# Hull lines as relu chains of diagonal products in PSUM, with the output add one unit later

### What is the reference?

```python
s = sigmoid(alpha)
t = max(x[:, None, :] + Wt[None, :, :], axis=-1) + bt      # 2048 x 512
z = t[:, :, None]
cvx = max(z * sl_cvx[None] + of_cvx[None], axis=-1)        # 8 lines
ccv = min(z * sl_ccv[None] + of_ccv[None], axis=-1)        # 8 lines
trop = s * cvx + (1.0 - s) * ccv
classical = gelu(x @ Wc + bc)
g = sigmoid(x @ Wg + bg)
out = (g * trop + (1.0 - g) * classical) @ Wd + bd
```

### What does the change do?

The first five lines of the convex side of each unit after the first become a chain in PSUM: TensorE multiplies `acc` by a diagonal matrix of the difference of two neighbouring slopes and adds it to the state, ScalarE puts a relu with the difference of the offsets over it, and so four times. VectorE then takes the maximum with the last three lines of that side, which GpSimd now makes. The base line of the concave side is a diagonal product too; its other seven lines are made by ScalarE, now into a ring of four tiles in SBUF, while the hull's states lie in PSUM. GpSimd makes the 24 diagonal matrices earlier in the program, while it has no other work. The add of a finished unit's product to `x` comes behind the first operation of the unit after the next gate (`add_out(u - 2)` in unit `u`). The max chain of the second tile is one step shorter on ScalarE and TensorE, and VectorE does that step. Three semaphores of an earlier stage are joined into one (`front_ps`), with the same waits; that part of the diff is left out below.

```diff
-        F1_ACT = 118
+        F1_ACT = 117
...
         row_of_x = sem("row_of_x"); max_step = sem("max_step"); merged = sem("merged")
-        line_ps = sem("line_ps"); line_used = sem("line_used"); base_ready = sem("base_ready"); rest_ready = sem("rest_ready"); 
+        rest_ready = sem("rest_ready"); diag_ready = sem("diag_ready")
+        base_ready = sem("base_ready"); base_ps = sem("base_ps"); line_made = sem("line_made"); pool_line = sem("pool_line")
+        hull_step = sem("hull_step"); hchain_ps = sem("hchain_ps"); hchain_act = sem("hchain_act")
+
+        CHAINED = 5
+        step_slope = W["b0"][:, 0:FT * (CHAINED + 1)].rearrange("p (f k) -> p f k", f=FT)
+        step_offs = W["b0"][:, FT * (CHAINED + 1):FT * 2 * CHAINED].rearrange("p (f k) -> p f k", f=FT)
+        HU = 2 * FT
+        FIRST_OPS = [(0, p) for p in range(1, 5)] + [(1, 1)] + [(0, p) for p in range(5, PP)] + [(1, p) for p in range(2, PP)]
+        UNIT_OPS = [(0, CHAINED), (0, CHAINED + 1), (1, 1), (0, CHAINED + 2)] + [(1, p) for p in range(2, PP)]
+        hull_ops = [(u, side, p) for u in range(HU) for side, p in (UNIT_OPS if u else FIRST_OPS)]
+        act_lines = [o for o in hull_ops if o[1] or not o[0]]
+        pool_lines = [o for o in hull_ops if not o[1] and o[0]]
+        STEP = {o: i + 1 for i, o in enumerate(hull_ops)}
+        SIDE_DONE = {(u, side): STEP[u, side, PP - 1] for u in range(HU) for side in range(2)}
+        CHAIN_ORDER = [(1, 0), (1, 1), (1, 2), (2, 0), (1, 3), (2, 1), (1, 4)]
+        RELU_ORDER = [(1, 0), (1, 1), (1, 2), (2, 0), (1, 3), (2, 1)]
+        for u in range(1, HU):
+            CHAIN_ORDER += [c for c in ((u + 1, 2), (u + 2, 0), (u + 1, 3), (u + 2, 1), (u + 1, 4)) if c[0] < HU]
+            RELU_ORDER += [c for c in ((u + 1, 2), (u + 2, 0), (u + 1, 3), (u + 2, 1)) if c[0] < HU]
+        CHAIN_AT = {c: i + 1 for i, c in enumerate(CHAIN_ORDER)}
+        RELU_AT = {c: i + 1 for i, c in enumerate(RELU_ORDER)}
+        LR = 4
+        line_ring = [W["w1e"][:, 0:HALF], W["w1e"][:, HALF:N], arena[:, 6 * HALF:7 * HALF],
+                     emptied[:, :, :].rearrange("p b c -> p (b c)")[:, 0:HALF]]
+        xn_flat = xn[:, :, :].rearrange("p t d -> p (t d)")
+        pool_ring = [[res[:, HALF:N], pool_max[:, 0:HALF], pool_max[:, HALF:N]], [xn_flat[:, 0:HALF], xn_flat[:, HALF:N], res[:, 0:HALF]]]
+        diag_homes = ([W["w1m"][:, k * P:(k + 1) * P] for k in range(4)] + [W["w2m"][:, k, :] for k in range(4)] +
+                      [W["win"][:, k * P:(k + 1) * P] for k in range(5)] + [W["woutT"][:, k * P:(k + 1) * P] for k in range(2)] +
+                      [W[w][:, 0:P] for w in ("W0T", "W1n", "W2n", "wlin", "wqT", "wkT", "WVu", "vbias", "blin")])
+
+        def diag(f, k):
+            return diag_homes[f * (CHAINED + 1) + k]
+
+        def hull_unit(u):
+            return u // 2, slice(u % 2 * HALF, (u % 2 + 1) * HALF)
+
+        def upper_state(u):
+            return ps[:, 2 * (u % 2):2 * (u % 2) + 2, :].rearrange("p b n -> p (b n)")
+
+        lower_state = ps[:, 4:6, :].rearrange("p b n -> p (b n)")
...
+            def diagonals():
+
+                pool.wait_ge(lines_table, 8)
+                pool.wait_ge(x_ready, 6)
+                for f in range(FT):
+                    for k in range(CHAINED + 1):
+                        i = pool.tensor_scalar(diag(f, k), ident[:], step_slope[:, f, k:k + 1], None, ALU.mult)
+                i.then_inc(diag_ready, 1)
+            diagonals()
...
 
-                def base(u):
-
-                    f, cols = u // 2, slice(u % 2 * HALF, (u % 2 + 1) * HALF)
-                    for side in range(2):
-                        pool.tensor_scalar(hull[:, u % 2, side, :], acc[:, f, cols], slope[:, side, f, 0:1], offs[:, side, f, 0:1],
-                                           ALU.mult, ALU.add).then_inc(base_ready, 1)
+                def lines(u):
+
+                    f, cols = hull_unit(u)
+                    if u == 1:
+                        pool.wait_ge(chain_act, CHAIN_STEPS - 2)
+                    else:
+                        pool.wait_ge(merged, 4)
+                    if u >= 3:
+                        pool.wait_ge(hull_step, SIDE_DONE[u - 2, 0])
+                    for k, p in enumerate(range(CHAINED, PP)):
+                        pool.tensor_scalar(pool_ring[u % 2][k], acc[:, f, cols], slope[:, 0, f, p:p + 1], offs[:, 0, f, p:p + 1],
+                                           ALU.mult, ALU.add).then_inc(pool_line, 1)
                 pool.wait_ge(lines_table, 4)
-                pool.wait_ge(base_ready, 2)
-                pool.wait_ge(chain_ps, CHAIN_STEPS)
-                pool.wait_ge(max_step, DVE_STEPS)
-                pool.wait_ge(chain_act, CHAIN_STEPS - 2)
-                base(1)
-                for u in range(2 * FT - 1):
-                    f, cols = u // 2, slice(u % 2 * HALF, (u % 2 + 1) * HALF)
+                lines(1)
+                lines(2)
+                for u in range(HU - 1):
+                    f, cols = hull_unit(u)
                     t = hull[:, u % 2, 0, :]
                     pool.wait_ge(c_read, 2 * FT + u + 1)
-                    pool.wait_ge(line_used, 2 * (PP - 1) * (u + 1))
+                    pool.wait_ge(hull_step, max(SIDE_DONE[u, 0], SIDE_DONE[u, 1]))
                     then(pool.tensor_tensor(t, t, hull[:, u % 2, 1, :], ALU.add))
                     then(pool.tensor_tensor(t, t, CL[f][:, cols], ALU.subtract))
                     then(pool.tensor_tensor(t, t, G[f][:, cols], ALU.mult))
                     pool.tensor_tensor(acc[:, f, cols], t, CL[f][:, cols], ALU.add).then_inc(fused_ready, 1)
-                    if u >= BASE_ACT - 2 and u + 2 < 2 * FT:
-                        pool.wait_ge(fused_ready, u + 1)
...
-                for u in range(2 * FT):
+                pe.wait_ge(chain_act, CHAIN_STEPS - 2)
+                pe.wait_ge(diag_ready, 1)
+
+                def line(out, u, k, start):
+
+                    f, cols = hull_unit(u)
+                    for b in range(2):
+                        m = mm(out[:, b * BLK:(b + 1) * BLK], diag(f, k), acc[:, f, cols][:, b * BLK:(b + 1) * BLK],
+                               start=start, stop=True, skip_group_check=True)
+                    return m
+
+                def base(u):
+
+                    if u:
+                        pe.wait_ge(hull_step, SIDE_DONE[u - 1, 1])
+                    if u >= HU - 2:
+                        pe.wait_ge(merged, 4)
+                    line(lower_state, u, CHAINED, True).then_inc(base_ps, 1)
+
+                def upper(u, k):
+
+                    if u >= HU:
+                        return
+                    if k:
+                        pe.wait_ge(hchain_act, RELU_AT[u, k - 1])
+                    else:
+                        if u >= 2:
+                            pe.wait_ge(hull_step, SIDE_DONE[u - 2, 0])
+                        if u >= HU - 2:
+                            pe.wait_ge(merged, 4)
+                    line(upper_state(u), u, k, k == 0).then_inc(hchain_ps, 1)
+                base(0)
+                pe.wait_ge(merged, 2)
+                upper(1, 0)
+                upper(1, 1)
+                upper(1, 2)
+                upper(2, 0)
+                gate(0)
+                upper(1, 3)
+                upper(2, 1)
+                upper(1, 4)
+                for u in range(1, HU):
+                    base(u)
+                    upper(u + 1, 2)
                     gate(u)
-                    if u:
-                        down(u - 1)
-                down(2 * FT - 1)
+                    upper(u + 2, 0)
+                    upper(u + 1, 3)
+                    upper(u + 2, 1)
+                    upper(u + 1, 4)
+                    down(u - 1)
+                down(HU - 1)
             tropical()
...
-                act.wait_ge(lines_table, 4)
+                made = 0
+
+                def lines(count):
+
+                    nonlocal made
+                    for _ in range(count):
+                        u, side, p = act_lines[made]
+                        f, cols = hull_unit(u)
+                        if made >= LR:
+                            act.wait_ge(hull_step, STEP[act_lines[made - LR]])
+                        if u >= HU - 2:
+                            act.wait_ge(merged, 4)
+                        A(line_ring[made % LR], acc[:, f, cols], ACT.Identity,
+                          bias=offs[:, side, f, p:p + 1], scale=slope[:, side, f, p:p + 1]).then_inc(line_made, 1)
+                        made += 1
+
+                def relu(u, k):
+
+                    if u >= HU:
+                        return
+                    act.wait_ge(hchain_ps, CHAIN_AT[u, k])
+                    A(upper_state(u), upper_state(u), ACT.Relu, bias=step_offs[:, u // 2, k:k + 1]).then_inc(hchain_act, 1)
+
+                def sigmoid(u):
+
+                    f, cols = hull_unit(u)
+                    act.wait_ge(c_ps, 2 * FT + u + 1)
```

(157 more changed lines are left out.)

### What did one profiled run look like?

The page is one execution under the profiler, slowest core; times in us unless marked ns, Lnnn a source line. Parts: engine busy times, 40 slices in busy tenths (PEclk is TensorE's granted clock), DMA queues, the critical chain, the costliest instruction groups (busy, mean ns, idle before and its releaser), DMA issues.

```text
span 1540.2 us, 17989 instructions
## 1 busy us (share of the span) xinstructions
PE 1240.2 (81%) x6547; PEld 677.9 (44%) x6565; DVE 1258.1 (82%) x2313; ACT 1032.4 (67%) x1252; POOL 649.9 (42%) x235
## 2 busy tenths in 40 slices
PE   5888987888899989999898877778777799872444
PEld 3455665787677657776454311112111122211223
DVE  6865667888533475778888799999999999988998
ACT  2063336665333334443654799999999999999996
POOL 0003620000000000000000299999999999996675
PEclk9988999999899999999999899999999999995555
DMA  9500000000000000000000522222222222210000
GB/s 381 190 15 0 1 3 27 1 2 1 1 1 1 1 1 1 1 1 1 1 1 1 167 104 103 89 110 110 110 88 104 109 110 99 93 54 0 1 0 28
DMA packets 19791, 81.20 MB, mean 53 GB/s; under 512 B 5371, under 2 KB 9347, under 8 KB 10627
## 3 DMA queue, kind: packets, MB, share of 16 engines
q1 hardware_dynamic: 18838, 73.76, 13.1%
q10 hardware_dynamic: 864, 6.29, 1.0%
HBM read 76.47 MB, written 1.47 MB: 51 GB/s over the span
## 4 chain that ended last, share of the span: by engine, by line
PE 34%; DVE 32%; issue 18%; ACT 13%; DMA 1%; POOL 1%; ACTq 0%; DVEq 0%; POOLq 0%
DVE mask L1989 15%; ACT ps L1367 7%; PE ps L773 6%; PE ps L815 4%; PE ps L894 4%; PE ps L796 4%; PE ps L885 3%; PE ps L584 2%; ACT xn L1229 2%; DVE xn L1632 1%; PE ps L688 1%; DVE XT L1636 1%; DVE stats L1393 1%; PE ps L971 1%; DVE arena L1472 1%
## 5 line engine op out<-in xcount | busy, mean ns | idle before, releaser
L1989 DVE SCALAR_TENSOR_TENSOR mask<-ps,w_Wt,mask 128x1024 f32<-128x1024 f32 x424 | 505.8, 1272 | 1.5 <-PE ps L971 1.5
L1333 ACT ACTIVATE ps<-ps,wstep 128x1024 f32<-128x1024 f32 x488 | 497.5, 1109 | 11.1 <-PE ps L971 8.1
L971 PE MATMUL ps<-arena,seld 96*128 96x512 bf16 x976 | 293.4, 386 | 78.1 <-ACT ps L1333 74.0
L495 POOL TENSOR_SCALAR arena<-arena,w_Wt 128x2048 f32<-128x2048 f32 x50 | 271.6, 5433 | 4.9
L468 POOL PARTITION_ALL_REDUCE arena<-arena x2 | 0.7, 372 | 518.4 <-DVE arena L1579 518.4
L773 PE MATMUL ps<-arena,xn 128*128 128x195 bf16 (+1 forms) x768 | 184.6, 275 | 30.8 <-DVE XT L1636 23.2
L971 PEld LDWEIGHTS ps<-arena,seld 96*128 96x128 bf16 x976 | 65.2, 98 | 279.2 <-ACT ps L1333 253.2
L971 PE MATMUL ps<-arena,selx 96*128 96x512 bf16 x544 | 164.7, 387 | 27.9 <-DVE mask L1989 25.2
L1229 ACT ACTIVATE xn<-arena 128x1024 bf16<-128x1024 f32 (+1 forms) x128 | 118.6, 933 | 58.2 <-PE ps L773 57.9
L773 PE MATMUL ps<-arena,XT 128*128 128x195 bf16 (+1 forms) x640 | 154.5, 283 | 0.0
L2029 DVE TENSOR_TENSOR arena<-arena,ps 128x1024 f32<-128x1024 f32 x112 | 128.2, 1214 | 7.2 <-ACT ps L1367 6.9
(11 more groups left out here) (355 smaller groups left out, 2188.2 us busy)
## 6 DMA issues: line engine op xcount, KB each, us to landing
mask<-dif_dram SPq DMA_DIRECT2D x25, 1024.0 KB, 4.6
xn<-dif_dram SPq DMA_DIRECT2D x13, 1024.0 KB, 4.7
arena<-dif_dram SPq DMA_DIRECT2D x13, 1024.0 KB, 4.6
arena<-in_adjT SPq DMA_DIRECT2D x10, 1024.0 KB, 8.8
arena<-in_adjT ACTq DMA_DIRECT2D x6, 1024.0 KB, 14.0
arena<-arena SPq DMA_DIRECT2D x12, 128.0 KB, 2.6
x<-in_x SPq DMA_DIRECT2D x1, 1024.0 KB, 7.5
w_w1e<-in_w1e SPq DMA_DIRECT2D x1, 1024.0 KB
```

The lines of the kernel that those rows point to most:

```text
L495: pool.tensor_scalar(pool_max, pool_max, W["Wt"][:, 3, D - KP + k + 1:D - KP + k + 2], None, ALU.max).then_inc(pool_step_d, 1)
L971: m = mm(ps[:, bank + b, :], sel.broadcast_to([3 * GF, P]), xg[:, g, c * BLK:(c + 1) * BLK], start=start, stop=True, skip_group_check=True)
L1333: A(state, state, ACT.Relu, bias=wstep[:, f, d + 1:d + 2]).then_inc(chain_act, 1)
L1989: V.scalar_tensor_tensor(dst, src, w, dst, ALU.add, ALU.max).then_inc(max_step, 1)
```

### How fast was the old version?

| | before |
|---|---|
| time, median of 3 | 1543.12 us (1540.93 to 1547.96) |
| profiled execution's own time | 1542.03 us |
| its span | 1540.2 us |
| busy TensorE / VectorE / ScalarE / GpSimd | 81% / 82% / 67% / 42% of the span |
| VectorE, the hull's maxima and minima (L2029) | 128.2 us, 112 operations |
| ScalarE, the hull's lines (L1367) | 127.8 us, 112 operations |

### What was expected?

TensorE at full clock was to set hull units of about 14.7 us in place of 17.2. Seven times 2.5 us, 17.5, plus about 3 at the start gave 1543 - 20.5, about 1522 us, between 1510 and 1542.

### What happened to the run time?

The kernel now needs 1.6% less time.

The changed kernel took 1520.74 us (median of four, 1516.20 to 1522.03), the kernel before 1545.54 us (1540.93 to 1547.96) beside it: a ratio of 0.9838, with a 95% interval of 0.9803 to 0.9872. The profiled execution has a span of 1514.5 us against 1540.2, so 25.7 us are to be found in the two traces. Nearly all of it lies in the hull and in the last steps of the row maxima ahead of it.

The account below looks back on a forecast made before the run.

Parts of the forecast that it names:

- full clock: TensorE in the hull: its granted clock was expected to go from 0.50 to 1.00 under the heavier load.
- a slow start: Unit 0 of the hull: TensorE reaches full clock only after it; counted within the about 3 us gained outside the units.
- The feared case: Hull: waits between TensorE and relus keep the clock low, units 27 to 30 us, about 1620 us; slower had 0.13.
- 14.7 us: Hull unit after the change, from TensorE's about 15.1 us at full clock, less where work is back to back.
- the earlier base: First unit of the hull: its base comes earlier; with the join at the chains' end, about 3 us gained.
- the join of the chains: End of the max chains before the hull: with the first unit's earlier base, about 3 us gained.
- The two terms: Hull units, seven times 2.5 us or 17.5 us, and the start, about 3 us: 20.5 us saved.
- 11 x 1.21 = 13.3 us: VectorE's 11 operations left in each hull unit after the first, six waiting for the one before: 13.3 us.

Follow-up runs that it names:

- the shortened kernel: The changed kernel with the second step of every convex chain left out, one diagonal product and one relu less in units 1 to 7: 1522.86 us, ratio 0.9867.

### Why was the prediction right, and where its sizes were off?

**The cause of the gain.** The kernel became 25 us faster since VectorE does 11 operations in a unit of the hull in place of 15, and ScalarE 12 in place of 15, and both engines had been full: a unit in the middle of the hull fell from 17.2 to 14.06 us. With four maxima per unit left out on VectorE alone the kernel before stayed at a ratio of 1.0010 (0.9991 to 1.0028) and units of 17.2 us, and VectorE waited for ScalarE's lines. With these four lines left out on ScalarE as well, and nothing put elsewhere, it fell to 0.9852 (0.9822 to 0.9881), units of 13.4 to 14.3 us. The change itself stands at 0.9838 (0.9803 to 0.9872). So relief for both makes nearly the whole gain, as the prediction had it; what TensorE and GpSimd do in their place costs about 1 us by the traces. Relief for ScalarE alone was not run; VectorE, busy 19.91 of 20 us before, leaves it little room.

**Where the 25.7 us lie.** Of the 25.7 us between the two profiled executions, 1.4 were there when the row maxima ahead of the hull began, where executions lie up to 8 us apart; they are not put down to the change. The hull's first maximum comes 3.4 us earlier, counted from the first of these row maxima. Units 0 to 7 gain 20.9 us: the five from 2 to 6 gain 3.14 each, units 1, 7 and 0 gain 2.6, 2.2 and 0.4, if the merge of GpSimd's row maxima, 2.3 us that moved from unit 1 to unit 0, is not counted.

**The clock, on which the prediction said that everything hangs.** It expected full clock once TensorE is loaded, after a slow start. So it came: a granted clock of 0.50 in the middle of the hull before, with TensorE busy 8.70 of 20 us; 0.85 in the first 20 us after, then 1.00 with TensorE busy without a gap, and 0.50 again at the very end, after TensorE had waited 5.50 us for GpSimd. The two levels, 1.2 and 2.4 GHz, are those of the Trainium skill's page "TensorE: Matmul & The Clock Gate", Part 1, which has the clock follow the engine's recent activity; the trace agrees with 0.50 and 1.00. The feared case, units of 27 us and more at half clock, did not arise.

**The unit's length was mis-sized.** The prediction put 14.7 us, from TensorE's 15.1 less 0.4 for work back to back, for which it gave no working. It had halved the 3.78 us that a gate shows at half clock, which gives 1.89 us for each of eight groups. A group's own record does last 1.88 us at full clock, but the next one starts before it ends: from start to start it is 1.72 us, and eight make 13.76 us. The Trainium skill's page "FP8 and Floating Point Precision" (section "TensorE Precision Notes") counts four passes for true FP32, and "TensorE: Matmul & The Clock Gate" (under "Wait — 56ns, not 53.3ns?") gives 215.7 ns for 512 columns at full clock. An estimate from these two pages is 2 x 4 x 215.7 ns = 1.73 us, and the trace agrees with 1.72. So a unit gained 3.14 us in place of 2.5, and the units together 20.9 in place of 17.5.

**The start.** About 3 us were expected from the earlier base and the join of the chains, the slow start included; 3.4 were measured up to the first maximum. VectorE no longer waits 3.68 us for the last product of the chains and does two operations more instead (2.4 us), and from the join to the first maximum it is 4.2 us in place of 6.3. The two terms together were 20.5 us; the traces show 24.3 from the row maxima on.

**What the prediction left out: the place of the add.** It gave no price to moving the add of a finished unit's product behind the next unit's first operation. With the add put back, the changed kernel's ratio rose to 0.9896 (0.9865 to 0.9926) and its unit to 15.46 us: the add waits for the down product, four maxima and minima wait for the add, and TensorE waits 1.14 us for the last of them before it may write a new state over it. So some 8 to 9 of the 25 us hang on this small part. Alone in the kernel before it does not help, 1.0026 (1.0004 to 1.0047), where the diagonal products that wait on VectorE's states do not exist.

**What sets a unit now.** The prediction made TensorE the bound, and that holds on one side only. A second gate product lengthened the unit by 1.48 of its 1.72 us, so TensorE has 0.24 us to spare. But one diagonal product and its relu taken out of each unit shortened it by nothing: the unit stayed at 14.06 us while TensorE waited 1.70 us for a relu. The chain of waits shows a loop of 14.06 us through the add, maxima and minima, a line, relu, sigmoid, relu, the last diagonal product and the down product. In the changed kernel as it stands the last diagonal product starts at the same distance from the add, 10.26 us, and 1.86 in place of 1.72 us after the product before it, so the same loop fits there; this was not tested by itself. Putting the sigmoid behind that relu, in one execution of the shortened kernel, broke this loop and made another of 14.19 us. VectorE's row was mis-sized as well: the prediction took 11 x 1.21 = 13.3 us, but in the changed kernel a maximum or minimum that takes the result of the one before starts 1.33 us after it and an independent one 1.14, and the row comes to 13.7 us without its wait. TensorE's 13.76 us, VectorE's 13.7 and the loops lie within half a microsecond of one another, so that a sum over TensorE alone came near is in part luck; which of them would be left as the bound if both loops were opened was not tried.

### What carries over to other kernels?

Where two engines are full in lockstep, price a change by what it takes off both: here relief for VectorE alone bought nothing. A third engine's idle time is a real resource, at the clock it will have under the new load and not at the one it shows while idle. Size back-to-back work by start-to-start times, not by the duration of a lone group. When all engines come within a few per cent of one another, the order of small operations, as an add behind one maximum instead of behind ten, can be worth a third of the gain: look for the loop that goes through several engines and comes back. Before a difference between two traces is put down to a change, count it from a point that both kernels reach in the same way, as executions of one kernel can lie 8 us apart there.

### What did the runs show of the hardware?

The granted clock of TensorE stayed at 1.00 with a gap of 1.14 us (add put back) or 1.70 us (one diagonal product left out) in each unit of 14 to 15 us; in the kernel before, with 8.70 of 20 us busy, in gaps of nearly 5 us, it stood at 0.50.

A float32 product of two times 512 columns starts 1.72 us after the one before it at full clock, and eight products of 128 columns each, with another stationary matrix for each, take 1.78 us: loading so many cost 0.06 us.

Of two operations on VectorE of 128 by 1024 float32, each recorded with 1.2 to 1.3 us, the second starts 1.33 us after the first where it takes the first one's result (1471.84 to 1473.18 us in the changed kernel) and 1.14 us after it where it does not (1464.38 to 1465.52).
